# Graph kernel on one core: gathers held back to a few quads before their consumer, and the convolutions' source indices fetched from ScalarE's queue

### What is the reference?

```python
N, E = 6250, 206250                 # nodes, edges sorted by destination
def mesh_conv(x, src, dst, ea, w1, b1, g, bt, w2, b2):     # twice
    m = jnp.concatenate([x[dst], x[src], ea], axis=-1) @ w1 + b1
    m = jax.nn.silu(group_norm(m, g, bt))
    m = m @ w2 + b2
    out = jax.ops.segment_sum(m, dst, num_segments=n)
    cnt = jax.ops.segment_sum(jnp.ones((dst.shape[0],), m.dtype), dst, num_segments=n)
    return out / jnp.clip(cnt, 1.0)[:, None]
...
# attention over the edges (once): q, k, v of 128 features, 8 heads
logits = (q[dst] * k[src]).sum(-1) * scale + (edge_attr @ ew + eb)
w = segment_softmax(logits, dst)
o = jax.ops.segment_sum(w[:, :, None] * v[src], dst, num_segments=n)
...
# graph attention ("gat", once): 4 heads, two softmaxes
e  = leaky_relu(e_src[src] + e_dst[dst]);  h_neigh = segment_sum(softmax(e) * h_src[src], dst)
e2 = leaky_relu(e_edge + e_dst[dst]);      h_edge_agg = segment_sum(softmax(e2) * h_edge, dst)
h = h_dst + h_neigh + h_edge_agg
```

### What was edited?

A gather now waits for its consumer instead of only for its buffer: in the convolutions for z of the quad three back (`LEAD = 2`: all but the two quads before it must be done), in attn for the score of the quad two back, in gat for the edge copy of the quad five back (`done(sem, n)` waits until n quads are done). The convolutions' source indices leave the group of metadata transfers and get a semaphore of their own; ScalarE issues their transfer three batches ahead, in the middle of a batch, and the gathers wait for it alone. `run_batches_ahead` hands ScalarE's step that third batch.

```diff
+def run_batches_ahead(eng, step):
+
+    with eng.Fori(0, BODY - 1) as j:
+        for c in range(RB):
+            step(*ahead_of(Batch(j, c)))
+    for i in range((BODY - 1) * RB, NBATCH):
+        step(*(b if b.i < NBATCH else None for b in ahead_of(Batch(i // RB, i % RB))))
+
+
+def ahead_of(b):
+
+    nxt = b.next()
+    after = nxt.next()
+    return b, nxt, after, after.next()
...
@@ conv_edges
+    LEAD = 2
...
+        idx_landed = [st.sem(f"idx_landed{c}") for c in range(RB)]
...
-        META = 5 * 16
+        META = 4 * 16
...
-                for dst, src in ((idx[:, b.c, :], w["src_b"][0, :, bass.ds(b.i * TB, TB)]),
-                                 (places[:, b.c, :], places_of(D, b.i * EB, EB)),
+                for dst, src in ((places[:, b.c, :], places_of(D, b.i * EB, EB)),
...
+            for c in range(RB):
+                sp.dma_start(idx[:, c, :], w["src_b"][0, :, c * TB:(c + 1) * TB]).then_inc(idx_landed[c], 16)
...
-                pool.wait_ge(meta_landed[b.c], (b.q + 1) * META)
+                pool.wait_ge(idx_landed[b.c], (b.q + 1) * 16)
                 for k in range(BQ):
-                    done(pool, z_ready, b.quad(k) - GQ + 1)
+                    done(pool, z_ready, b.quad(k) - LEAD)
...
-            def step(b, nxt, after):
+            def fetch_indices(b):
+
+                act.dma_start(idx[:, b.c, :], w["src_b"][0, :, bass.ds(b.i * TB, TB)]).then_inc(idx_landed[b.c], 16)
+
+            def step(b, nxt, after, third):
...
                     if nxt and k + 1 < BQ:
                         square(nxt, k + 1)
+                        if third and k + 1 == BQ - 1:
+                            fetch_indices(third)
...
-            run_batches(act, step)
+            run_batches_ahead(act, step)
...
@@ attention_edges
+    LEAD = 4 if gat else 1
...
                     done(pool, val_ready, b.quad(k) - GQ + 1)
+                    if gat:
+                        done(pool, edge_copied, b.quad(k) - LEAD)
+                    else:
+                        done(pool, part_ready, b.quad(k) - LEAD)
```

### What did one profiled run look like?

One profiled execution on the slowest core, in us unless ns is written; L12 is line 12 of the kernel. 1 busy time (PEld: TensorE's weight loads), 2 busy tenths in 40 slices (PEclk: granted clock), 3 DMA queues, 4 the chain that ended last, 5 costly groups with the idle time before them and its releaser, 6 DMA issues. The chain is left out here.

```text
span 14246.3 us, 223370 instructions
## 1 busy us (share of the span) xinstructions
PE 8781.0 (62%) x44330; PEld 6885.2 (48%) x44330; DVE 6724.7 (47%) x13576; ACT 4189.1 (29%) x19328; POOL 6563.4 (46%) x6618
## 2 busy tenths in 40 slices
PE   3666666665566666666355555565437777777774
PEld 2444444443344444444344444454337766666763
DVE  4555555555455555555544444444453333333335
ACT  0333333333233333333112222222103333333332
POOL 4555555552455555455155555555214444444441
PEclk7777777776677777777667777777657777778776
DMA  3333333332233333333244444444223334343332
GB/s 102 86 87 86 86 85 87 86 86 57 80 86 85 86 86 84 86 86 86 68 127 128 127 128 128 125 128 127 81 59 89 87 87 88 87 88 89 87 87 73
DMA packets 1712203, 1318.42 MB, mean 93 GB/s; under 512 B 623557, under 2 KB 1489167, under 8 KB 1711481
## 3 DMA queue, kind: packets, MB, share of 16 engines
q1 hardware_dynamic: 1471910, 772.17, 20.0%
q0 software_dynamic: 237088, 539.87, 15.0%
q10 hardware_dynamic: 2610, 1.32, 0.0%
HBM read 1252.35 MB, written 60.09 MB: 92 GB/s over the span
## 5 line engine op out<-in xcount | busy, mean ns | idle before, releaser
L530 POOL DMA_INDIRECT conv_gath<-b,conv_idx x3232 | 3248.9, 1005 | 3340.1 <-DMA conv_n<-in_n_b 2342.6
L566 PE MATMUL conv_sums<-conv_hot,conv_m 128*128 128x128 f32 x6464 | 1421.3, 373 | 1901.9 <-ACT conv_m L619 1304.4
L890 POOL DMA_INDIRECT gat_gath<-g,gat_idx x1616 | 1599.6, 990 | 2104.8 <-DVE gat_val L1143 1246.6
L890 POOL DMA_INDIRECT attn_gath<-kv,attn_idx x1616 | 1583.3, 980 | 1747.0 <-DVE attn_val L1143 946.0
L566 PEld LDWEIGHTS conv_sums<-conv_hot,conv_m 128*128 128x128 f32 x6464 | 1246.3, 272 | 2325.0 <-issue 1245.8
L654 DVE TENSOR_REDUCE conv_var<-conv_sq 128x32 f32<-128x512 f32 x808 | 550.4, 681 | 2784.2 <-ACT conv_sq L596 2262.3
L605 ACT ACTIVATE acc<-conv_sums,acc 128x1 f32 x3232 | 844.9, 261 | 2164.2 <-remote 1609.8
L552 PEld LDWEIGHTS conv_z<-conv_win,conv_hotT 128*128 128x128 f32 x6464 | 1004.9, 216 | 903.0 <-issue 873.2
L552 PE MATMUL conv_z<-conv_win,conv_hotT 128*128 128x128 f32 x6464 | 1035.1, 299 | 391.3 <-issue 348.8
L921 PE MATMUL gat_p_edge<-weta,gat_xeT 128*128 128x136 f32 x3232 | 904.7, 373 | 315.2 <-ACT gat_edge L992 171.3
L1012 ACT COPY small<-attn_smalls 40x127 f32 x1616 | 417.3, 258 | 2304.1 <-remote 1365.4
(11 more groups left out here) (364 smaller groups left out, 16325.7 us busy)
## 6 DMA issues: line engine op xcount, KB each, us to landing
conv_win<-a SPq DMA_DIRECT2D x3232, 64.0 KB
conv_places<-places SPq DMA_DIRECT2D x202, 512.0 KB
attn_win<-q SPq DMA_DIRECT2D x1616, 64.0 KB
gat_xeT<-in_xeT SPq DMA_DIRECT2D x404, 256.0 KB
conv_gath<-b,conv_idx POOLq DMA_INDIRECT x3232
attn_places<-places SPq DMA_DIRECT2D x101, 512.0 KB
gat_places<-places SPq DMA_DIRECT2D x404, 128.0 KB
attn_gath<-kv,attn_idx POOLq DMA_INDIRECT x1616
```

What stands on the lines that cost most here:

```text
L530: pool.indirect_dma_start(gath[:, b.c * BQ + k, t, :], None, b_table, bass.IndirectOffsetOnAxis(ap=idx[:, b.c, k * QT + t:k * QT + t + 1], ...
L566: mm = nc.tensor.matmul(sums[so][:, t * P:(t + 1) * P], m[:, k, t * P:(t + 1) * P], hot[:, k, t, :], start=True, stop=True)
L890: pool.indirect_dma_start(gath[:, b.c * BQ + k, t, :], None, table, bass.IndirectOffsetOnAxis(ap=idx[:, b.c, k * QT + t:k * QT + t + 1], a ...
```

### How long did it take before?

| | |
|---|---|
| time, median of 3 runs | 14259.91 us (14254.18 to 14265.53) |
| profiled execution: its time, its span | 14247.95 us, 14246.3 us |
| PE busy | 8781.0 us (62%), granted clock 0.724 |
| DVE busy | 6724.7 us (47%) |
| POOL busy | 6563.4 us (46%) |
| ACT busy | 4189.1 us (29%) |
| gathers, conv1 and conv2 (3232) | busy 3248.9 us, idle before them 3340.1 us |
| gathers, attn (1616) | busy 1583.3 us, idle before them 1747.0 us |
| gathers, gat (1616) | busy 1599.6 us, idle before them 2104.8 us |
| DMA | 1318.42 MB, mean 93 GB/s |

### What happened to the run time?

Change in run time: -7.6%.

The changed kernel takes 13179.39 us (median of 8, 13149.84 to 13214.66) against 14259.59 us for the kernel before on the same chip (median of 8): ratio 0.9244, 95% interval 0.9228 to 0.9259, 7.6% faster. Forecast were 13800 us, 3.2% faster: the direction was right, the size less than half of what came.

A forecast was written before the change was run, and what follows sets the result against it. Not busy engines (PE 62%) but holes over GpSimd's gather trains were taken to hold the kernel back. Giving back 260 us in the convolutions and 260 us in the last stage: 14260 - 520 + 60 = 13800 us, range 12900 to 14500.

The forecast's parts named there:

- ScalarE's holes: Each convolution batch: ScalarE, VectorE and finally TensorE stand still over GpSimd's 16 gathers; ScalarE 12.59 us in the batch cited.
- In the convolutions the train begins about 6 us later and stays whole; I give back a tenth of the holes, 260 us.: Convolutions: z of three quads comes within 10 us, so four quads are released nearly together; 260 us saved.
- all engines resume 2.7 us after the last gather: Convolution batch: ScalarE, VectorE and TensorE all resume 2.7 us after the last gather has been issued (5031.94 plus 0.94).
- In the attention nothing.: Attention: remote waits of about 1400 us over some 3000 us, none of it given back by the change.
- In the last stage a fifth of the holes, 260 us.: Last stage: releasing copies come one per quad, so a fifth of about 1300 us of remote waits is saved, 260 us.
- The index fetch costs at most 60 us.: Convolutions' index fetch on ScalarE's queue: 202 times about 0.3 us, at most 60 us added.
- It ends slower if each pause keeps its length and there are more of them.: Attention and convolutions: 202 more GpSimd pauses of 6.3 us give 15500 us, likelier 14900 us; slower had chance 0.27.
- these waits cost about 2600 us in the convolutions: Convolutions: ScalarE's remote waits, 538.3 + 268.0 of 2000 us, make about 2600 us over some 6560 us.
- its three terms: Time given back by stage: convolutions 260 us, attention nothing, last stage 260 us.
- The supposition "instructions": Holes: the engines need something, supposedly instructions, that comes through only when gathers pause; no size given.

### Why the change was worth more than forecast

**The main cause.** In the edge stages before the change, GpSimd's stream of gathers set the time: 16 gathers at 1.25 us make 20 us of a batch's 31, and the rest are its pauses. While gathers follow each other, the other engines slow down and stop; in the convolutions of the kernel before, ScalarE as the first resumes 2.9 us (median) after the last gather of a train. A pause then lasts until the engines reach the event that releases the next gather. The change put that event close behind the point at which the engines resume. The forecast's sum had no term for this; it gave back a share of ScalarE's holes, 520 us in all, less 60 us for the index fetch. GpSimd's idle time before the gathers fell by 635.8 us in the convolutions, 392.9 in attn and 55.6 in gat, together 1084 us; less 70 us by which the gathers themselves were busy longer, this is 1014 of the 1023 us between the two profiled spans. That the gathers make the holes is shown by leaving half of the convolutions' gathers out: against the kernel with the waits alone on the same chip, the two stages fell from 5877 to 4324 us, and the longest remote wait at ScalarE's summing line was 5.0 us instead of the changed kernel's 15.0.

**Near or well placed.** It is not the nearness. With the waits two quads farther back, but on the same kind of event and still the last to come, the ratio was 0.922, as with the change itself (0.9244). With waits about as near but on other events (all four quads of a convolution batch on one z, three to six quads back; in attn the weighing that stands just before the score) it was 1.0352, although each of these waits is weaker than the one in the change. And waits so far back that the metadata nearly always came later gave 1.0032.

**Which part did it.** With the waits alone the ratio was 0.9299, with the separate index fetch alone 0.9858. Alone, the fetch still releases a batch of gathers at once, when the indices land; it only lands them earlier. What it adds to the waits is half a per cent by ratios of two different chips, and so not shown.

**"In the convolutions the train begins about 6 us later and stays whole; I give back a tenth of the holes, 260 us."** This step failed. The four z of a batch are multiplied within some 10 us, that much was right, but the signal of the last one is held back by the train: in the changed kernel it was multiplied at 5021.19, under the train of twelve, and the gather that waits for it started at 5030.89, 3.01 us after the train. So the signal comes with the resumption, one quad's gathers (5 us) run while the engines work their way to the next z, and the remaining twelve follow. The one median pause of 11.1 us became two of about 3.3 us, and the stages lost 602 us instead of 260. The forecast moved the train as a block in a timeline that stayed fixed, where the releases themselves move with the engines. It also had all engines resume 2.7 us after the last gather; only ScalarE did (5035.54), VectorE's first instruction came 5.7 us after it (5038.62), and such ways are what a pause is made of.

**"In the attention nothing."** This failed as well: it gave 324 us. There each score releases one quad, and the score is the first thing that VectorE does when it resumes. The timeline before shows the weighing that released a gather 3.5 us behind that score, and with it a pause of 7.45 us:

```profile
8507.26 0.69 DVE L1077 TENSOR_TENSOR attn_prod<-attn_p_q,attn_gath 128x512 f32<-128x512 f32 x1 [7.92 <-remote]
...
8510.80 0.68 DVE L1143 TENSOR_TENSOR attn_val<-attn_gath,attn_sm 128x512 f32<-128x512 f32 x1
...
8512.29 1.03 POOL L890 DMA_INDIRECT attn_gath<-kv,attn_idx  x1 [7.45 <-DVE attn_val L1143]
```

and after the change:

```profile
7811.45 0.69 DVE L1107 TENSOR_TENSOR attn_prod<-attn_p_q,attn_gath 128x512 f32<-128x512 f32 x1 [3.98 <-remote]
...
7812.95 1.13 POOL L920 DMA_INDIRECT attn_gath<-kv,attn_idx  x1 [2.76 <-DVE attn_prod L1107]
```

From the resumption to the next gather it was 5.0 us and is 1.5 us; the median pause of the stage went from 6.5 to 3.1 us. This could have been seen beforehand: the order of score and weighing on VectorE is in the code.

**"In the last stage a fifth of the holes, 260 us."** Mis-sized: 72 us. The copies do come one per quad, but the largest named releaser of the gathers stayed the weighing (773.5 us after, 1246.6 before), and the median pause stayed where it was (5.0 before, 5.3 us after).

**"The index fetch costs at most 60 us."** It cost nothing that shows: with the fetch alone the kernel was 1.4% faster, and ScalarE is busy 32%.

**"It ends slower if each pause keeps its length and there are more of them."** That more trains bring more pauses is so, but the condition was not met here: there are twice as many trains in the convolutions (211 for 109 in conv1), but a pause does not have a fixed length. It is as long as the way to its releasing event. A slower kernel comes when that event is badly placed: with all four quads on one z the convolutions paused 13.7 us each time, and the kernel was 3.5% slower, with no more trains than before.

**What was counted, "these waits cost about 2600 us in the convolutions".** The forecast took ScalarE's remote waits for what could be saved. They do not follow the time. In the convolutions they fell from 2512.7 to 1631.0 us, by 882 us, and the stages by 602; with all four quads on one z they were 2486.6 us, less than before, in stages of 7059 us instead of 6559. In attn they fell by 129 us and the stage by 324. The idle time of the engine that sets the pace carries the sum: GpSimd's before the convolutions' gathers was 3340.1 us before the change, 2704.3 with it, and 3939.3 with all four quads on one z. These rows stood in the table (3340.1, 1747.0, 2104.8 us).

**Right and lucky.** That the holes lie over the trains of gathers was right, and so was the direction. But it was reached by a share of holes given back that no row supports, and two of its three terms were too small, so that the direction owes something to luck.

**The supposition "instructions".** The attn stage speaks against it. From 7600 to 9400 us of the kernel before, the DMA view lists no packet of the instruction queue, only these queues, and the holes are there all the same:

```profile
q0 software_dynamic: 45696, 124.84, 24.2%
q1 hardware_dynamic: 189580, 104.45, 20.3%
```

The Trainium skill ("Runtime: NRT & Kernel Launch", section "Instruction fetch mechanics") says that a taken branch to a target outside the resident pages costs a fetch and a stall. By that rule alone the attention would have had no holes in this stretch; its ScalarE waited 826.1 us at one line in it. So these holes are not that stall. In the convolutions the queue did move 106 packets between 4000 and 6000 us, so there this row does not exclude a share of it. What exactly a train of gathers blocks stays open; no run tried it.

**The clock.** The granted clock rose with the change (0.72 to 0.77 in the convolutions, 0.73 to 0.78 in attn, 0.77 to 0.80 in gat). Part of the way from the resumption to a release goes at the lower of the two levels: in one pause before, eight matmuls of the sums took 2.05 us (5007.84, clock 0.50) and 1.05 us later (5022.32, clock 1.00). No run separates what this adds. TensorE was busy 62% before and 63% after, and gat's clock rose while its stage gained little.

### What carries over to other kernels?

When one engine's stream of transfers sets the pace and its trains hold up the others, write the period as transfers plus pauses, and ask for every pause: which event ends it, and how much work lies between the engines' resumption and that event. Make each transfer wait for the first event behind the resumption, one piece per event, and check that this wait is really the last to come; a batch-wide release (metadata landed, one z for all) wastes the whole way. How near to its consumer the transfer is matters only as far as it decides these two things.

### What did the runs show of the hardware?

- Trains of indirect DMAs from GpSimd slow engines that have nothing to do with them. In one convolution batch of the kernel before, TensorE's matmuls of one group, for which the profile shows no wait, start 1.42 us apart (5030.21, 5031.63), and ScalarE stands 12.59 us, until 5035.54, for sums that were multiplied from 5022.32. It is also the signals that are late: of work done late under a train the engine that waits for it took notice only behind the train, 2.7 us in this case and 3.0 us for a z in the changed kernel (multiplied at 5021.19, last gather until 5027.88, next gather at 5030.89). With half of the gathers ScalarE's longest remote wait at the summing line was 5.0 us instead of 15.0.
- A lack of DMA bandwidth is unlikely: in the convolutions 86 GB/s before and 95 GB/s after, in attn 127 and 143 GB/s, with the DMA engines busy 31% to 50% of these stretches, and 25% within a hole (5028 to 5033). The Trainium skill ("DMA: Bandwidth & Descriptors", section "SWDGE vs HWDGE vs iDMA") says that an engine takes turns between the queue of software-made descriptors and that of hardware-made ones. That alone would let other transfers pass; between 5022 and 5036, under a train and its hole, 720 packets of the hardware-made kind moved 0.33 MB, which agrees.
- The kernel before took 14259.59, 13987.14 and 14206.48 us on the three chips, 1.9% apart. A difference of that size between two chips is no effect of a kernel.
